# A two-layer macaron block: the FFN's lower half as a thread of its own, reordered head, buffers and splits, zero products, a new order

### What is the reference?

```python
def fp4_quant_dequant(x):
    xb = x.reshape(shape[:-1] + (shape[-1] // BLOCK, BLOCK))
    scale = jnp.maximum(jnp.max(jnp.abs(xb), axis=-1, keepdims=True) / 6.0, 1e-12)
    xn = xb / scale
    return (_GRID[jnp.searchsorted(_MID, jnp.abs(xn))] * jnp.sign(xn) * scale).reshape(shape)

def _L0_ffn_ref(x, w_gate, w_up, w_down):        # width I = 704
    h = silu(fp4_linear(x, w_gate)) * fp4_linear(x, w_up)
    return fp4_linear(h, w_down)

def _L0_attn_ref(...):                           # 512 channels, 16 states
    x, z = jnp.split(hidden_states @ W_in, 2, axis=-1)
    x = silu(causal_conv4(x, conv_w) + conv_b)
    proj = x @ W_x                               # dt_low 16, Bm 16, Cm 16
    dt = softplus(dt_low @ W_dt + b_dt)
    h = exp(dt * A) * h + (dt * x) * B_t         # for each of 512 steps
    return ((h . C_t + x * D) * silu(z)) @ W_out

x = x + 0.5 * _L0_ffn_ref(_layernorm(x), ...)
x = x + _L0_attn_ref(_layernorm(x), ...)
x = x + 0.5 * _L0_ffn_ref(_layernorm(x), ...)
x = x + 0.5 * _L1_ffn_ref(_layernorm(x), ...)    # base + LoRA gated over 8 experts
x = x + _L1_attn_ref(_layernorm(x), ...)         # 16 heads of 16, ALiBi, causal
x = x + 0.5 * _L1_ffn_ref(_layernorm(x), ...)
```

### What was edited?

The lower half of the FFN (transposes, down products, residual) becomes a thread, 4, with steps of its own on TensorE and ScalarE. In the head the convolution of channel block m + 1 comes ahead of the tanh of block m; the softplus keeps its exponential in a buffer of its own (`ex`), and the tanh of z gets another (`zth`). The splits of q and k into three bf16 parts run two side by side, with the value products between them. The hidden width is padded with zeros from 704 to 768 for the transposes and the down products. A sixth thread on TensorE, number 5, issues one product by a zero matrix into an open accumulation each time the order calls it; the order calls it 1347 times, 351 of them in the first 634 of its 6339 places. The strings of digits for all five engines are new (those of the other engines keep their lengths).

```diff
-FRONT = 1024 + 5 * I + IK * P
+FRONT = 1024 + 3 * I + 3 * IK * P
...
-                ab = lambda f: [n for t in range(T) for n in [f"size{t}"] + (f(t + 1) if t < T - 1 else []) + [f"ht{t}a", f"ht{t}b", f"res{t}"]]
                 gu = lambda t: [f"gu{t}{p}" for p in pieces]
-                self.pe = Steps(sem(f"ffn_pe_{tag}"), ["x0", "x1"] + gu(0) + [
-                    n for t in range(T) for n in (gu(t + 1) if t < T - 1 else []) + [f"ht{t}a", f"ht{t}b", f"dn{t}"]])
+                self.pe = Steps(sem(f"ffn_pe_{tag}"), ["x0", "x1"] + [n for t in range(T) for n in gu(t)])
+                self.low_pe = Steps(sem(f"low_pe_{tag}"), [n for t in range(T) for n in (f"ht{t}a", f"ht{t}b", f"dn{t}")])
                 self.act = Steps(sem(f"ffn_act_{tag}"), ["x0", "x1"] + [f"th0{p}" for p in pieces]
-                                 + ab(lambda t: [f"th{t}{p}" for p in pieces]))
+                                 + [n for t in range(T) for n in [f"size{t}"] + ([f"th{t + 1}{p}" for p in pieces] if t < T - 1 else [])])
+                self.low_act = Steps(sem(f"low_act_{tag}"), [n for t in range(T) for n in (f"ht{t}a", f"ht{t}b", f"res{t}")])
...
-        one = fpart(2048, 2 * L)
-        dt = fpart(3072, 2 * L)
+        dt = fpart(2048, 2 * L)
+        ex = fpart(3072, 2 * L)
         gz = fpart(3072, 2 * L)
         lnx = fpart(4096, 2 * L)
+        zth = fpart(4096, 2 * L)
...
+        QV = {"qk0": ["v0"], "rest0": ["v1"], "last0": ["v2"], "qk1": ["v3"]}
+        att_pe = Steps(sem("att_pe"), ["x0", "x1"] + [n for u in range(2) for w in ("qk", "rest", "last") for n in [f"{w}{2 * u}", f"{w}{2 * u + 1}"] + QV.get(f"{w}{u}", [])]
...
+        CONVS = [("conv", 0)] + [e for m in range(1, C) for e in (("conv", m), ("tanh", m - 1))] + [("tanh", C - 1)]
...
+            def fifth():
+                for w, n in FFNS:
+                    yield from low(FFNS.index((w, n)), n)
...
-            weave(order, first(), second(), third(), ahead())
+            weave(order, first(), second(), third(), ahead(), fifth(), *idle)
...
-            eng.memset(one_row[:, :], 1.0)
+            eng.memset(w_dn[:, IK - 1, :], 0.0)
+            eng.memset(front[:, :], 0.0)
...
-            def keep(site):
-
-                bank = Y if mine["y"] else PD if mine["pd"] else None
-                for _ in range(KEEP.get(site, 0) if bank is not None else 0):
-                    eng.matmul(bank[:, :].rearrange("p (o l) -> p o l", o=L // P), zero16[:, :],
+            def keeper():
+
+                while True:
+                    yield
+                    assert mine["y"] or mine["pd"]
+                    eng.matmul((Y if mine["y"] else PD)[:, :].rearrange("p (o l) -> p o l", o=L // P), zero16[:, :],
                                minus16[:, :].rearrange("p (o l) -> p o l", o=1).to_broadcast([P, L // P, P]),
                                start=False, stop=False, skip_group_check=True)
...
-                yield from gate_up(0)
                 for t in range(T):
-                    if t < T - 1:
-                        yield from gate_up(t + 1)
+                    yield from gate_up(t)
+
+            def low(r, n):
+                for t in range(T):
                     down = f.bank(f"dn{t}")
                     for part, (lo, hi) in (("a", (0, 4)), ("b", (4, IK))):
                         yield
                         if part == "a":
-                            keep(f"{own} ht{t}")
                             eng.wait_ge(f.pool.sem, f.pool.after(r, f"rescaled{t}"))
-                            free(f"ht{t}")
+                            free(r, f"ht{t}")
                             dst = f.bank(f"ht{t}")[:, 0:4 * P]
                         else:
-                            free(f"dn{t}")
+                            free(r, f"dn{t}")
                             dst = down[:, D:D + 2 * P]
                         for m in range(lo, hi):
-                            rows = P if m < IK - 1 else IL
-                            mm = eng.transpose(dst[0:rows, (m - lo) * P:(m - lo + 1) * P], f.hq[:, t % 2, m * P:m * P + rows], ident[:, :])
-                        mm.then_inc(f.pe.sem, f.pe.step(f"ht{t}{part}"))
-                    yield
-                    keep(f"{own} dn{t}")
-                    eng.wait_ge(f.act.sem, f.act.after(r, f"ht{t}b"))
+                            mm = eng.transpose(dst[:, (m - lo) * P:(m - lo + 1) * P], f.hq[:, t % 2, m * P:(m + 1) * P], ident[:, :])
+                        mm.then_inc(f.low_pe.sem, f.low_pe.step(f"ht{t}{part}"))
+                    yield
+                    eng.wait_ge(f.low_act.sem, f.low_act.after(r, f"ht{t}b"))
                     for m in range(IK):
-                        rows = P if m < IK - 1 else IL
                         if m and m % 2 == 0:
                             yield
-                        eng.matmul(down[:, 0:D], f.h_t[0:rows, m, :], w_dn[0:rows, m, :], start=(m == 0), stop=False)
+                        eng.matmul(down[:, 0:D], f.h_t[:, m, :], w_dn[:, m, :], start=(m == 0), stop=False)
                     mm = eng.matmul(down[:, 0:D], ident[:, :], xx[:, n % NX, t, :], start=False, stop=True)
-                    mm.then_inc(f.pe.sem, f.pe.step(f"dn{t}"))
+                    mm.then_inc(f.low_pe.sem, f.low_pe.step(f"dn{t}"))
...
+                for w, m in CONVS:
+                    yield
+                    if w == "conv":
+                        eng.wait_ge(head_pe.sem, head_pe.after(i, f"in{m}"))
+                        eng.activation(xs[:, m, :], MB[m % 2][:, :], ACT.Identity, bias=CONVB(m), scale=CONVW(3, m)
+                                       ).then_inc(head_act.sem, head_act.step(f"conv{m}"))
+                    else:
+                        eng.wait_ge(head_dve.sem, head_dve.after(i, f"tap{m}3"))
+                        if m >= 2:
+                            eng.wait_ge(head_dve.sem, head_dve.after(i, f"silu{m - 2}"))
+                        eng.activation(mth[:, m % 2, :], xs[:, m, :], ACT.Tanh).then_inc(head_act.sem, head_act.step(f"tanh{m}"))
...
-                        eng.wait_ge(dt_saved[c % 2], 64 * (2 * i + 1))
-                    eng.activation(dt[:, c % 2, :], MB[(1 + c) % 2][:, :], ACT.Abs).then_inc(head_act.sem, head_act.step(f"abs{c}"))
+                        eng.wait_ge(head_dve.sem, head_dve.after(i, f"rest{c - 2}"))
+                    eng.activation(ex[:, c % 2, :], MB[(1 + c) % 2][:, :], ACT.Abs).then_inc(head_act.sem, head_act.step(f"abs{c}"))
...
+                def value(t):
+                    yield
+                    if t:
+                        eng.wait_ge(att_dve.sem, att_dve.after(r, f"v{t - 1}"))
                     for k in range(KD):
-                        if k:
-                            yield
-                        mm = eng.matmul((PG, PU)[n % 2][:, :], weights[:, k, u * P:(u + 1) * P], nr.hat_t[:, k, :],
-                                        start=(k == 0), stop=(k == KD - 1))
-                    mm.then_inc(att_pe.sem, att_pe.step(f"qk{n}"))
-                    for w, name in enumerate(("rest", "last")):
-                        yield
-                        keep(f"{name}{n}")
-                        eng.wait_ge(att_act.sem, att_act.after(r, f"{('one', 'two')[w]}{n}"))
-                        eng.matmul((PG, PU)[n % 2][:, :], minus16[:, :], qk_parts[:, n % 2, w, :], start=False, stop=True, skip_group_check=True
-                                   ).then_inc(att_pe.sem, att_pe.step(f"{name}{n}"))
-                for t in range(T):
-                    yield
-                    keep(f"v{t}")
-                    if t == 1:
-                        eng.wait_ge(att_act.sem, att_act.after(r, "three2"))
-                    if t >= 2:
-                        eng.wait_ge(att_dve.sem, att_dve.after(r, f"v{t - 2}"))
-                    for k in range(KD):
-                        mm = eng.matmul((PD, PG)[t % 2][:, 0:D], nr.hat_t[:, k, t * P:(t + 1) * P], w_v[:, k, :],
+                        mm = eng.matmul(PD[:, 0:D], nr.hat_t[:, k, t * P:(t + 1) * P], w_v[:, k, :],
                                         start=(k == 0), stop=(k == KD - 1))
                     mm.then_inc(att_pe.sem, att_pe.step(f"v{t}"))
+
+                for u in range(2):
+                    for n in (2 * u, 2 * u + 1):
+                        yield
+                        if n == 0:
+                            eng.wait_ge(att_act.sem, att_act.after(r, "x1"))
+                        if n >= 2:
+                            eng.wait_ge(att_act.sem, att_act.after(r, f"three{n - 2}"))
+                        for k in range(KD):
+                            if k:
+                                yield
+                            mm = eng.matmul((PG, PU)[n % 2][:, :], (w_q, w_k)[n % 2][:, k, u * P:(u + 1) * P], nr.hat_t[:, k, :],
+                                            start=(k == 0), stop=(k == KD - 1))
+                        mm.then_inc(att_pe.sem, att_pe.step(f"qk{n}"))
```

(96 more changed lines are left out.)

438 lines of the change are left out of this document (205 added, 233 removed).

### What does the profiler show before the change?

How to read it: one execution, slowest core, us unless ns; L and a number is a source line. 1 busy time by engine, 2 the same in 40 slices (tenths; PEclk the granted TensorE clock), 3 DMA queues, 4 the chain that set the end, 5 groups by cost and what they waited for, 6 DMA issues and landing times.

```text
span 4867.8 us, 52570 instructions
## 1 busy us (share of the span) xinstructions
PE 3920.1 (81%) x17423; PEld 1994.1 (41%) x17452; DVE 4003.6 (82%) x5964; ACT 2382.9 (49%) x4341; POOL 1616.1 (33%) x1036
## 2 busy tenths in 40 slices
PE   4466777888888888888797988879897887978777
PEld 2123343443435444343444443434444343534343
DVE  6587898898998989799787989889897988988622
ACT  2343454545555554555455464546555454555332
POOL 0143433332433334242333343334333342424200
PEclk8677788898989989899998989989898898988787
DMA  1577787667587766777567686677759668667300
GB/s 57 140 170 173 163 203 161 167 154 173 147 183 174 174 159 161 164 165 161 143 156 188 135 200 161 159 180 157 197 112 217 153 142 193 151 175 177 92 23 28
DMA packets 241427, 753.30 MB, mean 155 GB/s; under 512 B 37650, under 2 KB 132659, under 8 KB 171524
## 3 DMA queue, kind: packets, MB, share of 16 engines
q1 hardware_dynamic: 241156, 749.95, 65.1%
HBM read 647.30 MB, written 101.71 MB: 154 GB/s over the span
## 4 chain that ended last, share of the span: by engine, by line
PE 45%; DVE 29%; ACT 8%; DMA 7%; issue 6%; POOL 3%; SPq 2%; DVEq 0%; ACTq 0%; POOLq 0%
DVE state L1680 6%; PE m L1149 6%; PE m L1179 6%; DVE mt L1777 4%; DVE u L1675 3%; PE pd L1389 3%; PE y L1249 3%; PE m L1195 3%; DMA state<-dtx_scratch 2%; POOL state L758 2%; PE y L1262 2%; DVE front L1613 2%; PE m L1212 1%; DMA gz_scratch<-front 1%; PE pu L1365 1%
## 5 line engine op out<-in xcount | busy, mean ns | idle before, releaser
L758 POOL TENSOR_TENSOR state<-state,bc 128x1024 f32<-128x1024 f32 x512 | 1233.8, 2410 | 1716.2 <-DVE u L1675 1703.6
L1680 DVE TENSOR_TENSOR_SCAN state<-decay,u 128x1024 f32<-128x1024 f32 x512 | 1167.3, 2280 | 16.2 <-ACT decay L949 7.2
L1149 PE MATMUL m<-w_gu,hats_m 128*128 128x480 f32 (+1 forms) x1536 | 720.0, 597 | 60.1 <-DVE front L1591 40.4
L949 ACT ACTIVATE decay<-decay,a_neg 128x511 f32<-128x511 f32 x1024 | 675.5, 713 | 142.6 <-DMA decay<-dt_scratch 142.0
L1675 DVE TENSOR_TENSOR u<-state,bc 128x1024 f32<-128x1024 f32 x512 | 641.6, 1253 | 49.3 <-DMA state<-dtx_scratch 40.3
L1249 PE MATMUL y<-state,sel 128*32 128x512 f32 x2048 | 312.1, 687 | 214.4 <-POOL state L758 210.4
L1179 PE MATMUL m<-w_dn,front 128*128 128x256 f32 (+1 forms) x1536 | 441.7, 426 | 22.6 <-ACT front L883 21.9
L1149 PEld LDWEIGHTS m<-w_gu,hats_m 128*128 128x128 f32 x1536 | 284.9, 200 | 347.4 <-issue 194.1
L742 POOL TENSOR_TENSOR front<-front,hsc_m 128x704 f32<-128x704 f32 x128 | 193.0, 1508 | 688.4 <-DVE front L1496 688.4
L1179 PEld LDWEIGHTS m<-w_dn,front 128*128 128x128 f32 (+1 forms) x1536 | 294.6, 207 | 139.5 <-issue 56.2
L1195 PE MATMUL m<-hats_m,w_in 128*128 128x512 f32 x512 | 282.1, 676 | 54.0 <-DVE front L1649 17.9
(11 more groups left out here) (261 smaller groups left out, 7046.6 us busy)
## 6 DMA issues: line engine op xcount, KB each, us to landing
decay<-dt_scratch SPq DMA_DIRECT2D x256, 1024.0 KB, 7.3
state<-dtx_scratch SPq DMA_DIRECT2D x256, 1024.0 KB, 11.4
qk_scratch<-shared SPq DMA_DIRECT2D x64, 384.0 KB, 5.2
shared<-qk_scratch SPq DMA_DIRECT2D x384, 64.0 KB
kh<-qk_scratch SPq DMA_DIRECT2D x384, 64.0 KB
xs_scratch<-front SPq DMA_DIRECT2D x16, 1024.0 KB, 6.5
dt_scratch<-front SPq DMA_DIRECT2D x256, 64.0 KB, 5.9
dtx_scratch<-hats_m SPq DMA_DIRECT2D x256, 64.0 KB, 4.8
```

Source lines behind the costliest of these rows:

```text
L758: eng.tensor_tensor(st, st, bc[:, 1:2, :].to_broadcast([P, WIDE, L]), ALU.mult).then_inc(scan_pool.sem, scan_pool.step(f"c{r}{h}"))
L949: ins = eng.activation(d, d, ACT.Exp, scale=a_neg[:, g:g + 1])
L1149: mm = eng.matmul(f.bank(f"gu{t}{p}")[:, 0:2 * width], norm.hat_t[:, k, t * P:(t + 1) * P], w_gu[:, k, 2 * lo:2 * (lo + width)], start=(k ...
L1680: eng.tensor_tensor_scan(st, decay[:, n % ND, h * WIDE * L:(h + 1) * WIDE * L], u[:, :], 0.0, ALU.mult, ALU.add).then_inc(scan_dve.sem, sc ...
```

### How fast was the old version?

| what | value |
|---|---|
| measured time, median of 3 | 4851.23 us |
| the profiled execution's own time, and its span | 4869.6 us, 4867.8 us |
| granted TensorE clock, mean of the span | 0.877 |
| TensorE busy | 3920.1 us (81%), 17423 products |
| VectorE busy | 4003.6 us (82%) |
| ScalarE busy | 2382.9 us (49%) |
| GpSimd busy | 1616.1 us (33%) |
| chain that ended last | TensorE 45%, VectorE 29%, ScalarE 8%, DMA 7%, issue 6%, GpSimd 3% |

### What was predicted before the run?

No single engine bounds everywhere: VectorE's work plus unfilled waits from 2000 to 3000 us, a serial chain in the last 368 us. 4851 - 110 - 50 + 55 = 4746 us, range 4610 to 4870 us.

### Did it help?

Faster: a run takes 5.1% less time than it did.

The changed kernel takes 4602.27 us (median of 4 runs, 4595.01 to 4606.64), against 4852.04 us for the kernel before in the same comparison. The ratio is 0.9485, with a 95% interval of 0.9456 to 0.9514. It is faster by 250 us; the prediction was 105 us faster (4746 us), and the low end of its range was 4610 us.

The account below looks back on a forecast made before the run.

Parts of the forecast that it names:

- Faster, because waits of VectorE shrink: Whole kernel: new order and structure shorten VectorE's waits while needed arithmetic stays; faster by over 0.5% given 0.74.
- The term of 110 us for the waits: VectorE's waits for tanh (123.6 us), softplus (49.0) and value products (42.8), 215 us together; about half counted as gain.
- The zero products, counted as 50 us of gain and 55 us of cost: TensorE: half of 105 us clock gain counted as 50 us; a tenth of 547 us ahead of released work costs 55.
- densest at both ends: Zero products were said to be densest at the two ends, where the clock was 0.78, 0.82 and 0.80.
- The gain of the clock: At clock 0.91, TensorE's 115, 552 and 281 us at the ends would shrink by about 105 us together.
- the time of all zero products: On TensorE, 406 ns per product, 547 us for all, while TensorE is idle for 948 us.
- The way to the other side: TensorE's fixed order: half the zero products (273 us) delay real products, gains stay 160 us: about 4964 us; slower given 0.18.

### Why was the prediction wrong in size, and where it was right?

**The main cause.** The changed kernel is 250 us faster (4852.04 to 4602.27 us) by two effects. Without its zero products it takes 4699.71 us, so 152 of the 250 us are there (165 us against the kernel before on the chip of that run, 4864.59 us): this is the fifth thread, the head and the splits together with an order made for them. The zero products give the other 97 us, since they fill TensorE's waits and so keep its granted clock at 0.944 instead of 0.883. The parts do not add up one by one: with the head, the free fifth thread or the splits undone under the new order, the kernel takes 195, 290 or 446 us more, each more than the 165 us; the new head under the old order gains nothing (ratio 1.0053), and the zero products added to the old order cost 2.55%.

**Faster, because waits of VectorE shrink: right.** VectorE's work stayed (4003.6 and 3997.4 us), and its idle time fell from 864 to 600 us.

**The term of 110 us for the waits: too small, and in the wrong waits.** The prediction took half of 215 us, from VectorE's waits for tanh, softplus and value products. Without zero products these fell by 42, 2 and 8 us, 52 us together, while all of VectorE's idle time fell by 151.5 us (864.2 to 712.7). Most of the rest came from waits that the prediction did not name: for the sizes |x| of the hidden values, which ScalarE makes for the quantisation (37.2 to 11.8 us), for the transposed sums of attention (89.2 to 69.2 us), and for the stores of dt and of the gate (31.2 us to none). The fifth thread was thought to let the next gate and up products pass, and so to shorten the wait for tanh. With the FFN's lower half tied again in its old sequence against the upper half, under the new order, that wait did not come back (85.9 against 81.9 us). What the free thread does under this order is to let ScalarE's sizes pass its own residual copy of the tile before: tied, the wait for the sizes was 266.5 us, and the kernel took 4990.08 us. On this the Trainium skill (PSUM — Partial Sum Buffer, section Engine vs sequencer instructions) says that ScalarE's and VectorE's queues are strict FIFO; the trace agrees, as in the tied kernel the sizes started at 2142.61 us, right behind a copy that had waited 3.38 us for the down products. The old order with the same sequence had only the 37.2 us, so this gain too belongs to thread and order together.

**The zero products, counted as 50 us of gain and 55 us of cost: the step that failed most.** They were to come out near zero, and they gave 97 us. The gain was looked for at the two ends, since the clock was lowest there, and the middle's 0.91 was taken as what can be had. The middle went to 0.96. With only the zero products before 1000 us and after 4000 us the kernel took 4659.63 us: 40 us come from the ends and 57 from the middle. Nor are the zero products densest at both ends, as the prediction had it: 460 ran in the first 1000 us, 733 in the next 3000 and 154 in the last 598, so the end is no denser than the middle. The gain of the clock was mis-sized too: TensorE's own work fell by 243 us (3862.8 to 3619.5 us), as the clocks' ratio says, not by 105. And the time of all zero products, on which the cost was reckoned, was put at 547 us, 1347 times 406 ns; they kept TensorE busy for 353 us, since those that follow each other overlap. The Trainium skill (TensorE: Matmul & The Clock Gate, section What's actually happening) says that the throttled clock is the default and that activity releases it. The trace agrees: without zero products the clock was 0.883, and with all of them 0.944; the same products at the same places, each over 128 columns instead of 512, filled 144 instead of 353 us and gave 0.906 and 4669.92 us.

**The way to the other side was real.** Zero products that delay released work were named as the strongest way to a slower kernel, at 4964 us. It was seen, though not in the changed kernel: in the old order they gave 4978.41 us, and in the new order, issued 20 pieces later, 4888.08 us. That the first is near 4964 us is chance, as that kernel has none of the other gains which the 4964 us reckon with. In the changed kernel they stand in front of waits. TensorE's idle time fell there by 220 us for 353 us of zero products; in the old order it fell by 89 us for 306 us, and issued 20 pieces later by 57 us for 357 us.

**What stays open.** How much an order searched anew for the old structure would gain was not tried: the old structure can't run under the new order unless many pieces are moved. So the 165 us can't be split between structure and order. Zero products at places chosen for the old order were not tried either, nor was the padding of the hidden width from 704 to 768 undone alone. How much of the 290 us (thread tied) and the 446 us (splits undone) is the pieces' moves is open too.

### What carries over to other kernels?

A fixed interleave of several threads fits one structure: judge a change of structure together with an order made for it, since either alone can be slower than what one had (here 0.5% for a new head under the old order, 0.7 to 6% for parts undone under the new one). Zero products on TensorE paid here where they stood ahead of waits. Look at TensorE's idle time: it fell by 46 to 65% of what they took in the three kernels that gained (220 of 353 us with all, 104 of 159 with the ends alone, 66 of 144 with the narrow ones), and by 16 to 29% in the two that lost. Look for the clock's gain in the whole span, not only where the clock is lowest.

### What did the runs show of the hardware?

The mean granted clock does not follow TensorE's mean busy share alone. In two profiled runs TensorE was busy 84% of the span: with zero products at the ends alone the clock was 0.915, and with all of them issued 20 pieces later it was 0.895. The changed kernel was busy 86% at 0.944, and without zero products 82% at 0.883. A mean of 0.91 from 2000 to 3000 us, with TensorE busy 857 of 1000 us, still left room: in the changed kernel that stretch was at 0.96, with TensorE busy 900 us.

What a product is recorded with is not what it costs when others follow it. The zero products over 512 columns are recorded with 384 ns in the mean, but 1290 of them kept TensorE busy for 334.2 us, 259 ns each; in one place four in a row took 1.03 us.
